# Attention output brought into q_all by DMA transposes instead of TensorE, for seven of eight batches

### What is the reference?

```python
x = x + jnp.tanh(g_xattn[0]) * xattn(_layernorm(x), ctx_1024, mask, Wq, Wk, Wv, Wo)
x = x + jnp.tanh(g_ffn[0]) * ffn(_layernorm(x), ...)
# xattn
q = (text_hidden @ Wq).reshape(B, T_text, N_HEADS, HEAD_DIM).transpose(0, 2, 1, 3)
...
scores = jnp.einsum('bhtd,bhsd->bhts', q, k) / scale
scores = jnp.where(mask, scores, -jnp.inf)
attn = jax.nn.softmax(scores, axis=-1)
out = jnp.einsum('bhts,bhsd->bhtd', attn, v)
out = out.transpose(0, 2, 1, 3).reshape(B, T_text, N_HEADS * HEAD_DIM)
return out @ Wo
```

### What was edited?

For the first seven batches of a group the two `out` turns are gone. ScalarE copies `o_f` to the high part `o_hl[:, 0]` ahead of the fifth block's exponentials, GpSimd subtracts to get the low part `o_hl[:, 1]` after the fifth block's `p_hl`, and SyncE issues two DMA transposes from `o_hl` to `q_all`, ahead of a load of `ct_f` on the same queue. `o_hl` is one buffer: the next copy waits until both transposes have landed. The last batch of a group keeps its `out` turns. TensorE waits for the group's transposes before the output product.

```diff
-OUT_SLOTS, MAX_SLOT, ROW_SLOTS = ((4, 1), (5, 1)), (11, 3), ((0, 1), (0, 1))
+MAX_SLOT, ROW_SLOTS = (11, 3), ((0, 1), (0, 1))
...
+O_HI, O_LO = 4, 3
...
-    if has_last:
-        for j, (k, slot) in enumerate(OUT_SLOTS):
-            plan[k][slot].append(("out", j))
...
+        o_hl = sb("o_hl", [128, 2, Q], F16)
...
+            def out_back(b):
+
+                g, i = divmod(b, GB)
+                n = g * (GB - 1) + i + 1
+                for p, ready in enumerate((o_hi_ready, o_lo_ready)):
+                    sp.wait_ge(ready, n)
+                    sp.dma_start_transpose(q_all[:, i, p, :].rearrange("p (j r) -> p j r", j=NQ), o_hl[:, p, :]
+                                           ).then_inc(ot_in, 16)
+
             def batch(g, i, u, v, first, last):
                 b = g * GB + i
+                if b >= 3 and (b - 3) % GB < GB - 1:
+                    out_back(b - 3)
                 if b > 0:
                     sp.wait_ge(split_done, b * 2)
                 sp.dma_start(ct_f[:, :], ctxT[bass.ds(b, 1)].rearrange("b d s -> (b d) s")).then_inc(ct_in, 16)
...
             for g in range(G):
                 run(g)
+            for b in range(B - 3, B - 1):
+                out_back(b)
...
+                    if not first and k == O_LO:
+                        pool.wait_ge(o_hi_ready, g * (GB - 1) + i)
+                        nc.gpsimd.tensor_tensor(o_hl[:, 1, :], o_f[:, :, :].rearrange("p j d -> p (j d)"), o_hl[:, 0, :],
+                                                ALU.subtract).then_inc(o_lo_ready, 1)
...
+            def split_o(g, i):
+
+                n = g * (GB - 1) + i
+                act.wait_ge(o_ready, g * GB + i + 1)
+                act.wait_ge(o_act, g * GB + i + 1)
+                if n > 0:
+                    act.wait_ge(ot_in, n * 32)
+                nc.scalar.activation(o_hl[:, 0, :], o_f[:, :, :].rearrange("p j d -> p (j d)"), ACT.Copy
+                                     ).then_inc(o_hi_ready, 1)
...
             def normalise(b):
 
+                g, i = divmod(b, GB)
                 act.wait_ge(dve_o, b * 2 + 2)
+                if i > 0:
+                    act.wait_ge(o_lo_ready, g * (GB - 1) + i)
...
-                    fill(k, (0, 1))
+                    if k == O_HI and not first:
+                        split_o(g, i - 1)
...
                 pe.wait_ge(a_used, next_turn0)
+                pe.wait_ge(ot_in, (g + 1) * (GB - 1) * 32)
```

More of the change, by code:

```diff
@@ L65 @@
 POOL_CT, POOL_C = 5, 7
+O_HI, O_LO = 4, 3
 N_SEG = NQ * NSEG
-N_M, N_O = N_SEG + 1 + len(ROW_SLOTS), len(OUT_SLOTS)
+N_M, N_O = N_SEG + 1 + len(ROW_SLOTS), 2
+GROUP_TURNS = N_M * GB + N_O
 FIRST = [("seg", j) for j in range(N_SEG)] + [("max", 0), ("row", 0), ("row", 1)]
@@ L236, in build @@
         ot_hi = sem("ot_hi")
+        o_hi_ready = sem("o_hi_ready")
+        o_lo_ready = sem("o_lo_ready")
+        ot_in = sem("ot_in")
         dve_m = sem("dve_m")
@@ L312, in turns_before @@
             n_rows = len(ROW_SLOTS)
-            if i == 0:
-                return g * ((N_M + N_O) * GB) + N_M
-            return g * ((N_M + N_O) * GB) + i * (N_M + N_O) + N_M - N_O - n_rows
+            return g * GROUP_TURNS + (i + 1) * N_M - (n_rows if i else 0)
         def ln_of(g, has_next):
@@ L480, in masks, with out_turn @@
                                      ).then_inc(mask_ready, 1)
-            def out_turn(b, j, turn, a):
+            def out_turn(j, turn, a):
                 lo, hi = (0, 512) if j == 0 else (512, Q)
                 act.wait_ge(a_full, turn)
-                nc.scalar.activation(q_all[:, bass.ds(b[1], 1), 0, lo:hi].rearrange("p b q -> p (b q)"),
-                                     a_ps[:, a, 0:hi - lo], ACT.Copy).then_inc(ot_hi, 1)
+                nc.scalar.activation(q_all[:, GB - 1, 0, lo:hi], a_ps[:, a, 0:hi - lo], ACT.Copy).then_inc(ot_hi, 1)
+            def split_o(g, i):
[6 more added lines that the diff above has]
+                                     ).then_inc(o_hi_ready, 1)
             def exponentials(b, k, first, between=lambda: None):
@@ L514, in batch @@
                 b = g * GB + i
[L515 to L522, removed]
                 def next_keys(k, step):
@@ L545, in batch @@
                         exponentials(b, k, first, lambda: next_keys(k, 1))
-                    fill(k, (2, 3))
                     next_keys(k, 2)
@@ L582, in group @@
                 for j in range(N_O):
-                    out_turn((b_last, GB - 1), j, (g + 1) * ((N_M + N_O) * GB) - N_O + j + 1, j)
+                    out_turn(j, (g + 1) * GROUP_TURNS - N_O + j + 1, j)
                 if has_next:
@@ L745, in normalise @@
                 dve.wait_ge(dve_o, b * 2 + 2)
+                if b % GB > 0:
+                    dve.wait_ge(o_lo_ready, b // GB * (GB - 1) + b % GB)
                 nc.vector.tensor_tensor(o_f[:, 3:6, :], six[:, 1, :, 0:DV],
@@ L749, in normalise, with out_turn @@
                                         ).then_inc(o_ready, 1)
-            def out_turn(b, i, j, a):
+            def out_turn(g, j, a):
                 lo, hi = (0, 512) if j == 0 else (512, Q)
[L754 to L757, removed]
+                dve.wait_ge(ot_hi, g * N_O + j + 1)
+                nc.vector.tensor_tensor(q_all[:, GB - 1, 1, lo:hi], a_ps[:, a, 0:hi - lo], q_all[:, GB - 1, 0, lo:hi],
                                         ALU.subtract).then_inc(a_used, 1)
@@ L779, in take @@
                     row(1 - u, j, turn, bank)
-                elif kind == "out":
-                    out_turn(b - 1, i - 1, j, a)
             def batch(g, i, u, v, first, last):
@@ L808, in group @@
                 for j in range(N_O):
-                    out_turn(b_last, GB - 1, j, j)
+                    out_turn(g, j, j)
                 if has_next:
@@ L870, in group @@
                                                ALU.mult, ALU.add).then_inc(g_ready, 1)
-                next_turn0, taken = (g + 1) * ((N_M + N_O) * GB), [0]
+                next_turn0, taken = (g + 1) * GROUP_TURNS, [0]
                 def turns(number):
@@ L1073, in group @@
                 b_last, ln_next, ln_own = g * GB + GB - 1, *ln_of(g, has_next)
-                next_turn0 = (g + 1) * ((N_M + N_O) * GB)
+                next_turn0 = (g + 1) * GROUP_TURNS
                 for k in range(NC - LAG, NC):
```

### What did one profiled run look like?

How to read it: one execution, slowest core, us unless ns; L and a number is a source line. 1 busy time by engine, 2 the same in 40 slices (tenths; PEclk the granted TensorE clock), 3 DMA queues, 4 the chain that set the end, 5 groups by cost and what they waited for, 6 DMA issues and landing times.

```text
span 1661.4 us, 36032 instructions
## 1 busy us (share of the span) xinstructions
PE 1561.8 (94%) x15112; PEld 1170.3 (70%) x15112; DVE 1239.7 (75%) x2720; ACT 1000.2 (60%) x1437; POOL 924.1 (56%) x462
## 2 busy tenths in 40 slices
PE   6799999989999999998899999998989999999878
PEld 4377777765667777785567777777556777778645
DVE  5788888845788888863788888884478888887255
ACT  5677777763157777774317777776314777777321
POOL 0587887750048877783007777886102888778300
PEclk9799999999999999999999999999999999999979
DMA  9111111101011111111002111110100111110000
GB/s 319 54 53 43 62 48 58 47 12 42 1 37 51 56 52 43 43 43 54 1 1 65 43 43 44 62 48 20 53 1 23 44 62 52 58 43 2 1 1 12
DMA packets 33218, 74.61 MB, mean 45 GB/s; under 512 B 6688, under 2 KB 24320, under 8 KB 33056
## 3 DMA queue, kind: packets, MB, share of 16 engines
q1 hardware_dynamic: 27488, 66.80, 12.7%
q10 hardware_dynamic: 5568, 5.51, 1.2%
HBM read 70.46 MB, written 1.84 MB: 44 GB/s over the span
## 4 chain that ended last, share of the span: by engine, by line
PE 81%; DVE 11%; ACT 4%; issue 2%; DMA 1%; POOL 0%; POOLq 0%; DVEq 0%; SPq 0%
PE o_ps L1034 26%; PE sc_ps L1012 23%; PE sc_ps L935 15%; PE a_ps L986 7%; PE a_ps L935 4%; DVE sc_ps L766 2%; ACT p_f L501 2%; DVE xn L709 2%; PE a_ps L1000 1%; DVE o_f L746 1%; PE o_ps L986 1%; PE a_ps L990 1%; DVE q_all L698 1%; PE sc_ps L950 1%; DMA q_all<-in_wqT 1%
## 5 line engine op out<-in xcount | busy, mean ns | idle before, releaser
L412 POOL TENSOR_TENSOR p_hl<-p_f,p_hl 125x896 f16<-125x896 f32 x384 | 720.5, 1890 | 539.2 <-ACT p_f L501 538.8
L1034 PEld LDWEIGHTS o_ps<-keys,p_hl 125*128 125x128 f16 x9216 | 547.0, 97 | 81.1 <-POOL p_hl L412 21.1
L1034 PE MATMUL o_ps<-keys,p_hl 125*128 125x129 f16 (+4 forms) x9216 | 577.3, 213 | 11.6 <-ACT o_f L510 7.6
L1012 PE MATMUL sc_ps<-q_all,keys 128*125 128x448 f16 x2304 | 543.1, 356 | 14.7 <-ACT p_f L501 14.7
L766 DVE SCALAR_TENSOR_TENSOR sc_ps<-sc_ps,mask_c,shift_b 125x896 f32<-125x896 f32 x384 | 444.2, 1157 | 94.6 <-PE sc_ps L1012 82.7
L496 ACT ACTIVATE p_hl<-sc_ps 125x896 f16<-125x896 f32 x384 | 352.2, 917 | 263.5 <-DVE sc_ps L766 263.5
L709 DVE CUSTOM_DVE_ANT_0 xn<-a_ps,mask_b 128x500 f32<-128x500 f32 x609 | 395.2, 673 | 66.5 <-PE a_ps L986 43.6
L1012 PEld LDWEIGHTS sc_ps<-q_all,keys 128*125 128x125 f16 x2304 | 296.1, 137 | 124.5 <-ACT p_f L501 26.3
L501 ACT ACTIVATE p_f<-sc_ps 125x896 f32<-125x896 f32 x384 | 350.9, 914 | 0.0
L986 PE MATMUL a_ps<-keys,q_all 128*128 128x500 f16 x609 | 230.7, 380 | 6.9 <-DVE maxes L709 2.9
L610 ACT ACTIVATE p_f<-sc_ps 128x448 f32<-128x448 f32 x56 | 30.4, 543 | 209.8 <-PE sc_ps L935 209.8
(11 more groups left out here) (139 smaller groups left out, 1326.0 us busy)
## 6 DMA issues: line engine op xcount, KB each, us to landing
ct_f<-in_ctxT SPq DMA_DIRECT2D x32, 750.0 KB, 4.2
c_f<-in_ctx SPq DMA_DIRECT2D x32, 750.0 KB
mask_u<-in_maskT SPq DMA_DIRECT2D x32, 187.5 KB
q_all<-in_wqT SPq DMA_DIRECT2D x2, 1024.0 KB, 9.8
keys<-in_wo SPq DMA_DIRECT2D x2, 1024.0 KB, 10.7
p_f<-in_x ACTq DMA_DIRECT2D x4, 448.0 KB, 3.7
xg<-in_x ACTq DMA_DIRECT2D x4, 448.0 KB, 3.8
out<-xg ACTq DMA_DIRECT2D x4, 448.0 KB, 3.2
```

What stands on the lines that cost most here:

```text
L412: nc.gpsimd.tensor_tensor(p_hl[0:SP, k % NPB, 1, :], p_f[0:SP, k % 2, :], p_hl[0:SP, k % NPB, 0, :], ALU.subtract).then_inc(p_ready, 1)
L1012: mm = nc.tensor.matmul(sc_ps[k % 2][0:SP, a, 0:HALF], ct[u][kp][:, keys_k], q_all[:, b % GB, qp, a * HALF:(a + 1) * HALF], start=n_pass = ...
L1034: mm = nc.tensor.matmul(o_ps[:, bank, at:at + c1 - c0], p[:, q], cv[u][0:SP, k, c + c0:c + c1], start=k == 0 and t in (0, 3) and n == 0, s ...
```

### What were the times without the change?

| what | value |
|---|---|
| median of three runs | 1663.91 us |
| the profiled execution's own time | 1663.24 us |
| its span in the trace | 1661.4 us |
| TensorE matmul busy | 1561.8 us (94%) |
| VectorE busy | 1239.7 us (75%) |
| ScalarE busy | 1000.2 us (60%) |
| GpSimd busy | 924.1 us (56%) |
| share of TensorE in the chain that ended last | 81% |
| mean granted clock | 0.978 |

### What was expected?

The prediction took TensorE to bound the kernel inside a group. From 1663.9 us it took 23 us for the transposes and added 3 us for GpSimd's added work, giving 1644 us, with a range of 1634 to 1660 us.

### Faster or slower?

New time over old: 0.9871, so faster.

The changed kernel takes 1643.83 us (median of four runs, 1641.89 to 1644.16) against 1664.76 us of the kernel before beside it. The ratio is 0.9871, with a 95% interval of 0.9854 to 0.9889: 1.3% faster, 21 us. The profiled execution took 1641.89 us, its span is 1640.2 us.

A forecast was written before the change was run, and what follows sets the result against it.

The forecast's parts named there:

- The term of the transposes: On TensorE, seven f32 transposes taken out of 28 batches: 0.83 us a batch, 23 us gained in all.
- The term of GpSimd: On GpSimd, one more subtraction of about 1.89 us a batch ahead of its fullest stretch: 3 us charged in all.
- one gap of 1.39 us: GpSimd's idle time before the fifth key block, which the new subtraction was to fill.
- TensorE's lead of 0.8 us: TensorE ahead by 0.8 us, so the block after GpSimd's second key split comes about 0.9 us later relative to it.
- The estimate of 0.9 us of slack: At the block after GpSimd's second key split: about as much slack as its delay of about 0.9 us against TensorE.
- The strongest way to the other side: On SyncE's queue, a batch's two transposes take some 15 us, keys wait about 3 us: 84 us back, 1728 us; slower 0.15.
- The 35.40 us that the forecast called a batch: Length of one batch inside a group, with TensorE busy for 34.67 us of it.
- The 15.2 us: GpSimd busy without a gap for 15.2 us through both key splits, after the idle 1.39 us.

### Why was the prediction right?

The forecast was 1644 us, faster; measured were 1643.8 us. The cause is the one that it named: TensorE bounds the batch, and the change takes work from it. Two terms of its sum, a gain of 23 us and a loss of 3 us, were too large by about 2 and 3 us, and they cancelled. That the sum comes within 0.2 us is luck; the direction and a gain of some 20 us are not.

**The main cause: TensorE bounds each batch, and the change took 0.76 us of matmul time out of 28 batches.** A batch went from 36.13 to 35.37 us, TensorE's busy time in it from 35.40 to 34.64 us, and its idle time stayed at 0.73 us, at a granted clock of 1.00. 28 x 0.76 = 21.3 us, of 21 us measured. With seven f32 transposes put back on TensorE alone, and nothing on ScalarE or VectorE, the kernel took 1661.1 us against 1643.8 us without them, and its batch 36.07 us. So 0.70 us of 0.76 us is the transposes' own time. In the last batch of a group all of it came back, 29.09 to 29.86 us. What else the change took away (1.1 us of VectorE's work a batch, 0.3 us of ScalarE's, the two turns' hand-overs between the engines) is left with 0.06 us a batch, and the place where the transposes were put back, right behind a wait, may be all of that; it was not tried apart.

**The term of the transposes, 23 us, was 2 us too large.** It was taken as 0.83 us a batch from the distances of the first score matmuls of neighbouring key blocks in a group's last batch: 2.92 and 2.79 us with transposes less 2.44 us without. The subtraction is right for the second pair. The first distance begins at a matmul behind a wait of 0.61 us, and such a step is a little longer by itself. In the changed kernel the same step, now without transposes, is these rows of TensorE's timeline:

```profile
330.34 1.35 PE L1032 MATMUL sc_ps<-q_all,keys 128*125 128x448 f16 x6 [0.61 <-ACT p_f L528]
...
332.82 1.33 PE L1032 MATMUL sc_ps<-q_all,keys 128*125 128x448 f16 x6
...
335.27 1.33 PE L1032 MATMUL sc_ps<-q_all,keys 128*125 128x448 f16 x6
```

It is 332.82 - 330.34 = 2.48 us, and the next 2.45 us. So the transposes cost 0.44 + 0.34 = 0.78 us there, and 0.76 us over the whole batch. A step behind a wait wants a step behind a wait as its measure.

**The term of GpSimd, 3 us lost, was zero.** GpSimd makes the low f16 part of each key block's exponentials and has the new subtraction besides. The forecast put that behind the fifth block's low part, ahead of one gap of 1.39 us, had the ninth block's low part come 0.9 us later against TensorE, and charged 3 us without a sum. Its own figures, 1.89 us of work less the gap of 1.39 us plus TensorE's lead of 0.8 us, give 1.3 us and not 0.9 us; over a slack of 0.9 us that would be 0.4 us in each of the 24 batches that split keys, some 9 us. In the kernel the subtraction stands behind the fourth block's low part, where a second gap of 0.89 us is filled too. The place behind the fifth was not tried. Measured from the normalisation of the last batch's output, the ninth block's low part was ready at 284.22 - 258.84 = 25.38 us before and at 282.05 - 257.12 = 24.93 us after. It came 0.45 us earlier while TensorE came 0.76 us earlier, so it moved by 0.3 us against TensorE. TensorE takes it up at 285.16 us in the kernel before and at 282.67 us in the changed one, so the slack went from 0.94 to 0.62 us:

```profile
285.16 1.42 PE L1034 MATMUL o_ps<-keys,p_hl 125*128 125x129 f16 x24
```
```profile
282.67 1.42 PE L1054 MATMUL o_ps<-keys,p_hl 125*128 125x129 f16 x24
```

The first row is of the kernel before, the second of the changed one. The estimate of 0.9 us of slack was right, though no row stood behind it; the shift was not. With the copy, the subtraction and the DMA transposes all left out the kernel took 1643.3 us and 35.37 us a batch, the same as with all of it.

**It was a near thing, and the share of busy time did not show it.** GpSimd is busy for 59% of the span and for 30.18 of a batch's 35.37 us. Yet with the new subtraction made a second time over half of its columns, 0.99 us more for GpSimd in each batch, the kernel took 1653.6 us instead of 1643.8 us, and with it made a second time in full, 1.85 us more, 1676.0 us, which is slower than before the change. What counts in a batch that splits keys is the stretch from the third block's low part through both splits of the next keys, in which GpSimd has no gap, and the 0.62 us between its ninth low part and TensorE's use of it: the two runs cost 0.38 and 1.23 us a batch, which is 0.99 and 1.85 us less 0.61 and 0.62 us. The full second subtraction also cost 0.82 us in each group's last batch, which splits no keys; there TensorE waited for the fifth block's low part.

**The strongest way to the other side did not come about, by a wide margin.** The forecast feared that two transposes of 15 us would hold up the load of the next keys behind them on SyncE's queue, and gave slower a chance of 0.15. Each lands 2.9 us after its issue, both are issued from 264.15 to 268.04 us, and the load behind them is held by GpSimd's first key split until 273.60 us, which has nothing to do with them. They start 9.5 us ahead of that load, not 5 us as forecast, since the subtraction comes a block earlier. It lands 4.2 us later, where it did before, and ScalarE reads it from 285.67 us on. The wait that the change put ahead of the output product is met long before: the first group's last pair is issued from 332.77 to 337.20 us, and the output of its last batch is normalised from 355.3 us.

The Trainium skill says of such transposes, on the page Advanced Engine Details and Errata, section X-Bar Transpose (TRN2), that they "are as fast as regular DMAs". Time on the DMA engines for each MB is higher for the transposes of this case than for its plain loads: the packets of q1, SyncE's queue, took 12.7% of 16 engines' 1661.4 us for 66.80 MB before, 51 us of an engine per MB, and the 12.85 MB that came to it took 17.0% of 16 x 1640.2 us less that, some 1085 us or 84 us per MB. That is 1.7 times as much. But the loads come from HBM and the transposes from SBUF, and the packets that were added are all under 512 B (from 6688 to 58656 of them), so this compares two kinds of transfer and not a transpose with a plain copy of the same data, which no run here has. It is 39 us of engine time a batch, 2.4 us on each of the 16 engines, at a DMA share of 0.21, and it delayed nothing.

**The 35.40 us that the forecast called a batch** was no batch. The period is 36.13 us. Nothing in its sum hung on it, since the conclusion that TensorE bounds the batch holds with 35.40 us busy of 36.13 us as well. The 15.2 us that it gave for GpSimd's stretch without a gap were 17.1 us in that trace: its rows ended inside the stretch.

**What stays open.** The 0.06 us a batch that the transposes put back did not return, and about 2 us of the time besides, which lie outside the batches; and why the stretches between groups scatter (151.9 to 155.6 us, with a granted clock of 0.99 to 0.96). That scatter can hide or feign up to 3 us of one group's gain where only the total is looked at.

### What carries over to other kernels?

Where one engine is busy for 98% of a repeated stretch, moving an operation off it was worth the operation's own issue time in that stretch, times the repetitions (28 x 0.76 us here). Measure it from start to start of the neighbours (0.33 us for three f32 transposes that the profile lists at 273 ns each), and compare a step behind a wait only with another behind a wait. An engine that takes the work over is judged by its gapless stretch and the slack at the end of that, not by its share: here about 0.6 us more would have been free, by the two runs, 0.99 us more cost about half of the gain (9.8 of 21 us), and 1.85 us more cost all of it and 11 us besides. Between two traces, compare the periods of the repeated stretch; within a kernel they agreed to 0.03 us, where whole runs scatter by 2 us.

### What did the runs show of the hardware?

- A DMA transpose of 128 x 896 f16 values from SBUF to SBUF held SyncE's queue for 1.23 us at its issue, where a plain load of 750 KB held it for 0.35 us, and it landed after 2.9 us.
- Seven f32 transposes of 128 x 128 took 0.70 to 0.76 us of TensorE, about 0.11 us each in a row, though the profile gives 273 ns for one: four in a row span 0.66 us in it, so their records overlap.
- GpSimd's f32 less f16 subtraction took 1.89 us for 128 x 896 and 1.04 us for 128 x 448 (medians of 28), with both operands in SBUF: not in proportion.
